# Layer norms with tokens on partitions: the scaled tiles written by ScalarE instead of VectorE

**Trace summary.** One profiled execution on the slowest core, in us unless ns is written; L12 is line 12 of the kernel. 1 busy time (PEld: TensorE's weight loads), 2 busy tenths in 40 slices (PEclk: granted clock), 3 DMA queues, 4 the chain that ended last, 5 costly groups with the idle time before them and its releaser, 6 DMA issues. The chain is left out here.

```text
span 1751.4 us, 28333 instructions
## 1 busy us (share of the span) xinstructions
PE 1589.2 (91%) x8746; PEld 874.3 (50%) x8747; DVE 1044.9 (60%) x2824; ACT 812.3 (46%) x1663; POOL 277.9 (16%) x465
## 2 busy tenths in 40 slices
PE   6997879888999994469999999999779999999999
PEld 3684546666689994223333333333444444444443
DVE  7544476674434448777888888887433444344443
ACT  4433324342435552335667666667523333333333
POOL 0000000334314446211411212121200000000000
PEclk9999899999999997678999999999779999999999
DMA  2999400001611232220210001000241022202200
GB/s 110 171 117 127 50 19 1 26 21 47 242 29 60 61 109 75 68 76 30 82 38 19 25 34 38 25 14 2 97 99 33 22 54 54 48 9 52 54 7 6
DMA packets 122231, 98.53 MB, mean 56 GB/s; under 512 B 39273, under 2 KB 105710, under 8 KB 120950
## 3 DMA queue, kind: packets, MB, share of 16 engines
q1 hardware_dynamic: 114966, 85.19, 24.0%
q0 software_dynamic: 4608, 9.48, 1.5%
q10 hardware_dynamic: 2536, 2.36, 0.4%
HBM read 58.77 MB, written 38.04 MB: 55 GB/s over the span
## 5 line engine op out<-in xcount | busy, mean ns | idle before, releaser
L1230 DVE TENSOR_TENSOR arena_b<-arena_b,arena_a 128x512 f32<-128x512 f32 x256 | 177.1, 693 | 273.4 <-ACT arena_b L1428 263.9
L1121 DVE TENSOR_REDUCE arena_b<-low 128x1 f32<-128x512 f32 x384 | 252.3, 685 | 44.2 <-PE low L1823 40.0
L1398 ACT ACTIVATE arena_c<-high 128x512 f32<-128x512 f32 (+3 forms) x426 | 217.0, 540 | 97.0 <-PE high L1844 95.4
L1823 PE MATMUL low<-arena_a 96*128 96x512 bf16 (+3 forms) x640 | 227.2, 364 | 22.7 <-DMA arena_a<-qk_parts 10.8
L1428 ACT ACTIVATE arena_b<-low,arena_b 128x512 f32<-128x512 f32 x192 | 131.7, 687 | 212.2 <-PE low L1914 212.1
L1914 PE MATMUL low<-xnT,arena_a 128*128 128x512 f32 x384 | 196.8, 595 | 0.8 <-DVE arena_c L1211 0.8
L1823 PEld LDWEIGHTS low<-arena_a 96*128 96x128 bf16 x640 | 64.2, 101 | 217.8 <-DVE arena_b L1121 107.2
L1856 PE MATMUL high<-arena_c,arena_b 128*32 128x512 f32 (+3 forms) x1280 | 157.0, 546 | 0.5 <-ACT arena_c L1398 0.5
L1844 PE MATMUL high<-arena_a 99*128 99x512 bf16 (+3 forms) x426 | 149.0, 355 | 1.9 <-ACT arena_c L1398 1.8
L1398 ACT ACTIVATE arena_c<-low 128x512 f32<-128x512 f32 (+1 forms) x214 | 115.7, 541 | 52.4 <-PE low L1844 51.7
L1924 PE MATMUL low<-arena_b,arena_a 128*128 128x512 f32 x256 | 132.8, 601 | 5.5 <-DVE arena_b L1230 5.5
(11 more groups left out here) (306 smaller groups left out, 2406.1 us busy)
## 6 DMA issues: line engine op xcount, KB each, us to landing
arena_a<-leaf_rows SPq DMA_DIRECT2D x8, 2048.0 KB, 14.1
xbuf<-arena_b SPq DMA_DIRECT2D x2, 7680.0 KB, 54.7
arena_a<-in_w SPq DMA_DIRECT2D x4, 2048.0 KB, 19.4
arena_a<-qk_parts SPq DMA_DIRECT2D x28, 192.0 KB
arena_b<-xbuf SPq DMA_DIRECT2D x80, 64.5 KB, 1.8
ytok<-arena_b SPq DMA_DIRECT2D x2, 2048.0 KB, 32.5
arena_a<-in_f SPq DMA_DIRECT2D x2, 2048.0 KB, 10.0
arena_a<-qk_parts SPq DMA_DIRECT2D x28, 128.0 KB
```

The costliest lines, as they stand in the source:

```text
L1121: nc.vector.tensor_reduce(got, bank[r % SB][:, 0:w], X, ALU.max).then_inc(bank_read, 1)
L1230: nc.vector.tensor_tensor(h, h, pbc[:, c % 2, k // KF, :], ALU.mult).then_inc(weighed, 1)
L1398: nc.scalar.activation(PT[:, n % WR, q0:CH], bank[SB + n % SB][:, q0:CH], ACT.Exp).then_inc(exp_done, 1)
L1823: nc.tensor.matmul(bank[r % SB][:, 0:w], QS[0:M_ROWS, u, qt * P:(qt + 1) * P], KS[0:M_ROWS, u, CH * s:CH * s + w], start=True, stop=True). ...
```

**Starting point.**

| | before |
|---|---|
| median of 3 executions | 1752.05 us (1745.91 to 1752.15) |
| profiled execution, its own time | 1753.22 us |
| span of the trace | 1751.4 us |
| TensorE matmul busy | 1589.2 us (91%) |
| VectorE busy | 1044.9 us (60%) |
| ScalarE busy | 812.3 us (46%) |

**Computes.**

```python
def _layernorm(x, axis=-1, eps=1e-05):
    m = jnp.mean(x, axis=axis, keepdims=True)
    v = jnp.var(x, axis=axis, keepdims=True)
    return (x - m) / jnp.sqrt(v + eps)
...
h = _L0_tok_ref(x, ...)                      # embedding, convolution
h = h + _L0_attn_ref(_layernorm(h), ...)     # landmark attention
h = h + _L0_ffn_ref(_layernorm(h), ...)      # shared layer and two banks of 8 routed experts
h = h + _L1_attn_ref(_layernorm(h), ...)     # causal attention
h = h + _L1_ffn_ref(_layernorm(h), ...)      # 8 leaves weighted by a tree of sigmoids
return h
```

**Change tried.** VectorE no longer writes the scaled tiles. It makes two small factors for each chunk of 4 tiles, 1/sd and -mean/sd, in buffers of their own, and ScalarE writes each tile as `Identity(x * scale + bias)` with those factors as operands per partition. A new semaphore hands the factors over. ScalarE does the scaling of a chunk in the loop step in which VectorE did it; in the second and third norm its later work (the copy of the turned chunk, and in the second norm the two parts of queries and keys) moves one round of the loop back, and in the first norm the last chunk's scaling stands ahead of the Gelus of the shared layer.

```diff
--- before.py
+++ after.py
@@ -260,6 +260,8 @@
         ln_xc = sb("ln_xc", [P, 2, CH])
         ln_sq = sb("ln_sq", [P, 2, CH])
         ln_sd = sb("ln_sd", [P, 2, TC])
+        ln_rs = sb("ln_rs", [P, 2, TC])
+        ln_nm = sb("ln_nm", [P, 2, TC])
 
 
         V = arena_a[:, :].rearrange("p (t f) -> p t f", t=NT)
@@ -423,7 +425,7 @@
         cleared, loaded1, loaded2 = sem("cleared"), sem("loaded1"), sem("loaded2")
         logits_ready, exg_ready, oneh_ready = sem("logits_ready"), sem("exg_ready"), sem("oneh_ready")
         prefix_ready, routed, tables_ready = sem("prefix_ready"), sem("routed"), sem("tables_ready")
-        stat_ready, sdt_ready = sem("stat_ready"), sem("sdt_ready")
+        stat_ready, sdt_ready, rstd_ready = sem("stat_ready"), sem("sdt_ready"), sem("rstd_ready")
         xt_ready, xtT_mm, xnT_ready, added = sem("xt_ready"), sem("xtT_mm"), sem("xnT_ready"), sem("added")
         sh_mm, sh_gelu, shy_ready, shy_added = sem("sh_mm"), sem("sh_gelu"), sem("shy_ready"), sem("shy_added")
         put, rows_loaded = [sem(f"put{k}") for k in range(BK)], [sem(f"rows_loaded{s}") for s in range(XS)]
@@ -701,15 +703,22 @@
                 last = nc.vector.bn_aggr(out=mv[:, s, q, :], in_=stats[:, s, q, :])
             last.then_inc(stat_ready, 1)
 
-        def scale_dve(dve, n, c, out):
+        def scale_dve(dve, n, c):
             s = c % 2
             dve.wait_ge(sdt_ready, (n - 1) * NC + c + 1)
-            nc.vector.reciprocal(ln_sd[:, s, :], ln_sd[:, s, :]).then_inc(dve_step, 1)
+            if (n - 1) * NC + c >= 2:
+                dve.wait_ge(xt_ready, (n - 1) * NC + c - 1)
+            nc.vector.reciprocal(ln_rs[:, s, :], ln_sd[:, s, :]).then_inc(dve_step, 1)
             step[0] += 1
             dve.wait_ge(dve_step, step[0])
+            nc.vector.scalar_tensor_tensor(ln_nm[:, s, :], mv[:, s, :, 0], -1.0, ln_rs[:, s, :], ALU.mult, ALU.mult).then_inc(rstd_ready, 1)
+
+        def scale_act(act, n, c, out):
+            s = c % 2
+            act.wait_ge(rstd_ready, (n - 1) * NC + c + 1)
             for q in range(TC):
-                last = nc.vector.tensor_scalar(out(q), hN[:, TC * c + q, :], mv[:, s, q, 0:1], ln_sd[:, s, q:q + 1],
-                                               ALU.subtract, ALU.mult)
+                last = nc.scalar.activation(out(q), hN[:, TC * c + q, :], ACT.Identity, bias=ln_nm[:, s, q:q + 1],
+                                            scale=ln_rs[:, s, q:q + 1])
             last.then_inc(xt_ready, 1)
 
         def root_act(act, n, c):
@@ -725,6 +734,12 @@
         def keep_act(act, n, c, o):
             act.wait_ge(xtT_mm, (n - 1) * NC + c + 1)
             nc.scalar.copy(xnT[:, c * CH:(c + 1) * CH], o).then_inc(xnT_ready, 1)
+
+        def xt1(c):
+            return lambda q: xtm[:, TC * c + q, 0:P]
+
+        def x2(c):
+            return lambda q: y1[:, TC * c + q, :]
 
         def x3(c):
             return lambda q: ln_xc[:, c % 2, q * P:(q + 1) * P]
@@ -941,15 +956,13 @@
                 nc.vector.tensor_tensor(put_at[:, :, ts].rearrange("p k t -> p t k"), tk(slot), per_token(C_TRASH),
                                         ALU.add).then_inc(routed, 1)
 
-            def xt1(c):
-                return lambda q: xtm[:, TC * c + q, 0:P]
             then(nc.vector.tensor_copy(xtm[:, :, P:P + 1].bitcast(I32), tokid.unsqueeze(2)))
             then(nc.vector.memset(acc[:, 0], 0.0))
             dve.wait_ge(loaded, 16 * 10)
             dve.wait_ge(loaded1, 16 * 7)
             for t in range(STEPS1 + 1):
                 if (c := chunk_at(t, NORM_AT)) is not None:
-                    scale_dve(dve, 1, c, xt1(c))
+                    scale_dve(dve, 1, c)
                 if t < NT:
                     soft1(t)
                 if 1 <= t <= NT:
@@ -972,7 +985,7 @@
                 dve.wait_ge(shy_added, c + 1)
                 then(nc.vector.tensor_tensor(h, h, bs2.unsqueeze(1).to_broadcast([P, TC, P]), ALU.add))
                 shared[0] += 1
-            scale_dve(dve, 1, NC - 1, xt1(NC - 1))
+            scale_dve(dve, 1, NC - 1)
             place(NC - 2)
             share()
             pick(NC - 1)
@@ -1080,8 +1093,6 @@
                 dve.wait_ge(v1_mm, c + 1)
                 add_v(c, bank[4 + c % 2][:, :]).then_inc(v1_copied, 1)
 
-            def x2(c):
-                return lambda q: y1[:, TC * c + q, :]
             for c in range(NC + 1):
                 if c < NC:
                     dve.wait_ge(rows_loaded[c], 16 * (ALLB // XS + 1))
@@ -1090,7 +1101,7 @@
                     then(last)
                     stats_dve(dve, 2, c)
                 if c >= 1:
-                    scale_dve(dve, 2, c - 1, x2(c - 1))
+                    scale_dve(dve, 2, c - 1)
                 if 3 <= c < CB + 3:
                     first_projection(c - 3)
             dve.wait_ge(loaded3, 16 * 5)
@@ -1187,9 +1198,7 @@
                     dve.wait_ge(p3_done, 2 * NC)
                     stats_dve(dve, 3, c)
                 if c >= 1:
-                    if c >= 3:
-                        dve.wait_ge(xtT_mm, 2 * NC + c - 2)
-                    scale_dve(dve, 3, c - 1, x3(c - 1))
+                    scale_dve(dve, 3, c - 1)
 
             dve.wait_ge(loaded3, 16 * (5 + 4))
             dve.wait_ge(node_mm, 1)
@@ -1327,6 +1336,9 @@
                     keep_act(act, 1, c, bank[6])
                 if (c := chunk_at(t, ADD_AT)) is not None:
                     root_act(act, 1, c)
+                if (c := chunk_at(t, NORM_AT)) is not None:
+                    scale_act(act, 1, c, xt1(c))
+            scale_act(act, 1, NC - 1, xt1(NC - 1))
 
             def gelus(c):
                 for k in range(KF):
@@ -1362,17 +1374,19 @@
             def part2(n):
                 act.wait_ge(r1_done, n + 1)
                 nc.scalar.copy(parts_of(n % 2, n // 2)[:, 1, :], x_of(n % 2, n // 2)).then_inc(p2_done, 1)
-            for c in range(NC + 1):
+            for c in range(NC + 2):
                 if c < NC:
                     root_act(act, 2, c)
-                if c >= 1:
-                    keep_act(act, 2, c - 1, bank[6 + (c - 1) % 2])
-                if 2 <= c < CB + 2:
-                    part1(2 * (c - 2))
-                    part1(2 * (c - 2) + 1)
+                if 1 <= c <= NC:
+                    scale_act(act, 2, c - 1, x2(c - 1))
+                if c >= 2:
+                    keep_act(act, 2, c - 2, bank[6 + c % 2])
                 if 3 <= c < CB + 3:
-                    part2(2 * (c - 3))
-                    part2(2 * (c - 3) + 1)
+                    part1(2 * (c - 3))
+                    part1(2 * (c - 3) + 1)
+                if 4 <= c < CB + 4:
+                    part2(2 * (c - 4))
+                    part2(2 * (c - 4) + 1)
             for c in range(CB):
                 if c >= 1 and c + 1 < CB:
                     store_parts(act, c + 1)
@@ -1412,11 +1426,15 @@
                     later_part1(c, x, n)
                 elif kind == "part2":
                     later_part2(c, x)
-            for c in range(NC + 1):
+            for c in range(NC + 2):
                 if c < NC:
                     root_act(act, 3, c)
-                if c >= 1:
-                    keep_act(act, 3, c - 1, bank[1 + (c - 1) % 2])
+                if 1 <= c <= NC:
+                    if c >= 3:
+                        act.wait_ge(xtT_mm, 2 * NC + c - 2)
+                    scale_act(act, 3, c - 1, x3(c - 1))
+                if c >= 2:
+                    keep_act(act, 3, c - 2, bank[1 + c % 2])
             act.wait_ge(node_ready, 1)
             nc.scalar.activation(node, node, ACT.Sigmoid).then_inc(node_sig, 1)
             act.wait_ge(loaded3, 16 * (5 + 4))
```

**Forecast.** The prediction took TensorE as the busy engine in the first norm, waiting for VectorE's softmax, and as pacing the third. Its terms, -6 + 3 + 2 + 0.5, sum to about zero: predicted 1751.5 us, range 1743 to 1759.

**After the run.** Run time stayed within half a per cent, up by 0.27%.

The change made the kernel slower: median 1755.6 us (1750.04 to 1767.78) against 1750.54 us before (1745.91 to 1758.3), 19 executions each; ratio 1.0027, 95% interval 1.0014 to 1.004, about +4.7 us. The profiled execution has a span of 1752.7 us (its own time 1754.47 us). VectorE's busy time fell from 1044.9 to 1021.5 us, ScalarE's rose from 812.3 to 848.6 us.

What follows compares the result with a forecast made beforehand.

Steps and rivals of the forecast that it cites:

- VectorE leaves the softmax of norm 1 earlier: First norm: 0.9 us of each of TensorE's seven waits for VectorE's softmax goes, about 6 us gained.
- The first Gelu behind the last chunk's scale: End of first norm: ScalarE scales the last chunk ahead of the Gelus; first Gelu about 3 us later, TensorE waits.
- Norm 2: Second norm: in four rounds VectorE waits for ScalarE's scale, copy and part one after the other; taken as 2 us later.
- The slow scale that was to be saved: Second norm: VectorE loses one scale that took 2.88 us, besides 1.1 us a chunk.
- the copy that ScalarE's queued loads stand behind: End of second norm: ScalarE's queued loads start only after its last copy, 736.11 before the change; no separate price.
- Norm 3: Third norm: paced by TensorE's 1.09 + 1.71 us of partly overlapping work a chunk; one added handoff costs about 0.5 us.
- The size of ScalarE's scale: First norm: four calls on ScalarE cost at least 4 x 0.30 = 1.2 us, fitting into its idle time.

**Why the prediction was wrong.**

I forecast no change (1751.5 us against 1752.05 us, from -6 + 3 + 2 + 0.5 us), and the kernel became 4.7 us slower (ratio 1.0027, 1.0014 to 1.004). The median after, 1755.6 us, lies inside the range of 1743 to 1759 us, but the change is a loss and not nothing. The first three terms were real places; two of them were sized too small.

- **VectorE leaves the softmax of norm 1 earlier, forecast -6 us: right.** TensorE's seven waits for the softmax fell from 11.5 to 5.8 us, and the stretch of the first attention became 7.2 us shorter (5.8 us in the trace with norm 1 alone on ScalarE).
- **The first Gelu behind the last chunk's scale, forecast +3 us: right in kind, measured +5.4 us.** The first Gelu started 3.9 us later, because ScalarE waits for VectorE's factors, scales for 1.65 us, and only then loads the Gelu table (1.28 us), which it had done while VectorE was still working; the forecast does not name that load. The other 1.5 us are TensorE's four matmuls behind its wait of 5.75 us: 2.08 and 1.51 us for two each instead of 1.12 and 1.02. With only that scale moved behind the first four Gelus, the stretch from VectorE's last add to the ranks went back from 25.8 to 20.6 us (before 20.4), and the ratio to before from 1.0027 to 0.9995 (0.9979 to 1.001).
- **Norm 2, forecast +2 us: this step failed; it measured +6.3 us** (65.0 to 71.3 us from the last expert matmul to the first of the second attention). The prediction named the chain, VectorE waiting for ScalarE's scale, copy and part in four rounds, and then took 2 us for it without adding it up. The durations are 1.65 + 0.56 + 0.69 us, in the trace a wait of 2.77 us per round, 11.1 us in four. VectorE's saving does not cover it: from the first statistics to the last chunk but one its waits grew by 10.3 us and its adds of the expert rows by 1.2 us, while the scales that it no longer writes gave back 8.4 us. The slow scale that was to be saved (2.88 us) was saved only in part: adds of the expert rows now run beside the GpSimd instruction, 2.19 to 2.27 us instead of 1.13, in three rounds. The end of norm 2, where the last two scales, turns and copies now follow each other on ScalarE, was named only as the copy that ScalarE's queued loads stand behind, with no price of its own.
- **Norm 3, forecast +0.5 us: no difference seen.** TensorE paces it with the same 1.09 and 1.71 us a chunk.

Main cause: norm 2, where ScalarE's new scales stand ahead of the copy and the parts that the other engines wait for. With ScalarE scaling norm 2 alone the kernel took 1756.99 us against 1749.54 us, ratio 1.0041 (1.0024 to 1.0058); with norm 1 alone on ScalarE the ratio is 0.999 (0.9971 to 1.0009).

Inside norm 2, from its first statistics to the start of its last copy, the trace shows 42.4 us before and 48.3 us after. Of these 5.9 us, 3.3 lie in the rounds up to VectorE's reciprocal for the last chunk but one (38.6 to 41.9 us) and 2.6 behind it (3.8 to 6.4 us). The loss of the rounds is the order of ScalarE's work and not its amount: with copy and parts ahead of root and scaling, the same work, the rounds took 37.8 us. That edit alone made the end 7.5 us, and its ratio of 1.0015 (0.9998 to 1.0032) still overlaps that of the change. With the last two chunks given back to VectorE as well, rounds and end took 38.5 and 5.6 us, and the ratio fell to 0.9994 (0.9976 to 1.0012), clear of the change. With only those two chunks given back the rounds stayed at 42.5 us and the ratio at 1.0034 (1.0015 to 1.0053). What is left at the end is almost all one scale that met a GpSimd instruction and took 2.8 us instead of 1.1; an end without that meeting was not tried.

The size of ScalarE's scale was underrated too: at least 1.2 us a chunk by an instruction of four columns, and it took 1.65 us, where VectorE needed 1.12. The Trainium skill has this price: by the page "ScalarE: Activation LUTs", section "What ACT_TABLE_LOAD costs", an activation takes 186 ns and 0.833 ns a column, each per-partition operand adds about 93 ns, and back-to-back ones overlap by about 93 ns. An estimate from that page for 128 columns, scale and bias is 186 + 107 + 186 = 479 ns, and for four in a row 4 x 479 - 3 x 93 = 1.64 us. The trace agrees: a median of 478 ns for one in norm 2, and 1.65 us for four.

**What to carry to other kernels.**

Moving work from a busy engine to an idle one moves it into that engine's order: look at what stands behind it there, and add up, round by round, the serial chain from the handoff to the point at which the first engine needs something back. Where a loop hands work to and fro, do the returns that are ready before the new work, and put a long wait behind instructions that are ready, not in front of them. An instruction that is slow beside another engine's instruction is slow as a pair: taking it away can put the next one in its place, as the adds of the expert rows did here in part.

**What the runs showed of the hardware that was not expected.**

- Two kinds of VectorE instructions with their inputs in SBUF stretched beside GpSimd's TENSOR_TENSOR: a scale of four tiles from 1.12 to 2.88 us, the weighted add of four tiles from 1.13 to between 2.19 and 2.92 us. The projections' VectorE instruction, which has one of its inputs in PSUM, took 1.41 us for two beside the same GpSimd instruction, as without it. The Trainium skill has a reason for it, in "SBUF — State Buffer", section "Who interferes with whom": a VectorE instruction with two inputs in SBUF, or in a two-port mode, contends with GpSimd for a port pair that the two engines share, and one with at most one input in SBUF and outside those modes does not. The durations agree with it in kind; whether the scale runs in a two-port mode no run shows, and none took GpSimd's instruction away.
- TensorE came back slow from one wait: after 5.75 us without work the granted clock was 0.50 (1.2 GHz) over the next two matmuls, which took 2.08 us instead of 1.12. In the kernel before, the wait at the same place was 1.8 us, and the clock behind it was 1.00 (2.4 GHz). So the longer wait cost more than its own length.
